# Eight tiles of a CIN layer grouped 1, 1, 1, 1, 2, 2 in place of 1, 1, 1, 2, 3

## The chip, the cores and the metric

One Trainium2 chip, all 8 cores. Each core runs the same program on 64 of the 512 batch rows and has its own copy of tables and weights; no core waits for another. The time is in microseconds on the device, that of the slowest core.

## What is computed

A recommendation model: 39 embeddings of 16 numbers per batch row, three cross layers (CIN), and a tower of three dense layers. The reference, cut to what matters:

```python
e = stack([tbl_f[ids[:, f]] for f in range(39)], axis=1)      # (512, 39, 16)
x0 = xk = e
for W in (f0, f1, f2):                                         # 39*39x128, 128*39x128, 128*39x128
    z = einsum('bfd,bgd->bfgd', x0, xk).reshape(b, f * g, d)
    xk = einsum('bpd,pm->bmd', z, W)
    outs.append(xk)
h = concatenate([concatenate(outs, axis=1).sum(-1), dense_ctx], axis=1)
h = maximum(h @ W_top1 + b_top1, 0)
h = maximum(h @ W_top2 + b_top2, 0)
y = h @ W_top3
```

## The kernel before

**Tiles and groups.** A core's 64 batch rows are 8 tiles of 8 rows; with 16 numbers per embedding a tile has 128 columns (`P`). Layer 2 runs tile by tile. The preparation of x and layer 1 run by groups of tiles, `GROUP_TILES = (1, 1, 1, 2, 3)`: group 0 is tile 0, and so on, group 3 is tiles 3 and 4, group 4 is tiles 5, 6 and 7. A group is prepared while the tiles of the group before it are in layer 2.

**x of a group.** GpSimd fetches rows of the tables with indirect DMAs into `xg` (L357). A gather brings 120 rows, 40 features times 3 batch rows; a group of 1, 2 or 3 tiles needs 3, 6 or 8 of them (`GATHERS`), 23 in all. Gather i waits until gather i - 2 has landed, from the seventh on. The first 9 (`EARLY`) stand ahead of everything else on GpSimd; the others stand between its additions, as the table `LATE` says: in tile 0 two behind the first addition and one behind each of the next four, in tile 1 two behind each of four.

Layer 1 needs x twice: `one_side`, with every feature repeated over three blocks of rows, and the same shifted by 0 to 20 features, three shifts at a time, in seven steps (`ZB`). For groups 0 to 2 (`DIRECT = 3`) TensorE makes both: `spread(g)` (L743, six matmul records) spreads the gathered rows into PSUM, ScalarE copies that to `one_side` (`one_side_out`, L404), and seven `shift(g, k)` (L752) give the shifted forms, which VectorE reads in PSUM. `spread` of group g is issued ahead of tile g - 1's first bank. For groups 3 and 4 x goes through DRAM: SyncE waits for the group's gathers, writes xg into `x_other` and `x_one` (`write_x`, L304), waits for these writes, and reads them back in the two forms (`read_x`, L319, L327).

**Layer 1 of a group.** `turn(g)` (L664) transposes `one_side` in TensorE, one matmul per tile; ScalarE copies it to `xs` (`turn_out`, L410), the scales of layers 2 and 3. For a group from DRAM ScalarE also copies `one_side` to PSUM (`one_copy_out`, L416). VectorE multiplies the forms in seven `products` (L516), TensorE sums them in seven `layer1` matmuls (L675) into `c_ps`, ScalarE and VectorE split the result into a high and a low part (L420, L521).

**Layer 2 of a tile.** Ten banks j of up to four features; each is three matmuls of 512 columns (L699, L700, L703) into one of four PSUM banks (`y_ps`). A bank of kind A is scaled by ScalarE in four instructions (`multiply`, L431) and added up by GpSimd (L379, then L388 into `part`); a bank of kind D is scaled and added by VectorE (L544, L548). VectorE adds the two sums of tile t in tile t + 1 (`add_halves`, L562, at bank 5, tile 0's at bank 6) and makes `cur2` (L589, bank 7); TensorE then forms the gram matrix of tile t (L717) after bank 9 of tile t + 1. Layer 3 and the tower follow behind tile 7.

**What sets the order.** It is written by hand: each engine runs its own program, and tables of slots say at which bank a step stands. A slot counts banks from the first bank of a group, so slot 12 of group 3 is bank 2 of tile 4. `TURN_SLOTS`, `PRODUCT_SLOTS`, `L1_SLOTS` and `C_SLOTS` have an entry for each group but the last, for what is done for the next one. ScalarE turns out (and copies) one slot behind TensorE's `turn`. `SHIFT_SLOTS` places the shifts of a direct group at banks 1 and 2. The weights of layer 3 (`w2`, in the place of `w1`) are loaded by a DMA that ScalarE issues at the end of its tile 3 (`W2_TILE`, L473); the tower's weights (`tops`) by SyncE behind the last group's reads (L339).

The steps that the change reaches: `turn` (L655 on), `spread` (L736 on), `one_to` (L253), `gather` (L352), the loops of `scalar` (L453 on), `vector` (L609 on) and `tensor` (L764 on).

Of the kernel before, what the change touches and what calls it, by code (L numbers as in the profile page):

```python
# [13 lines left out]
P = 128  # L14
# [10 lines left out]
N2 = H2 // P  # L25


GROUP_TILES = (1, 1, 1, 2, 3)
NG = len(GROUP_TILES)
FIRST_TILE = [sum(GROUP_TILES[:g]) for g in range(NG)]  # L30
GROUP_OF = [g for g in range(NG) for _ in range(GROUP_TILES[g])]
CMAX = max(GROUP_TILES) * P

# [5 lines left out]
ROWS = KB * NF  # L39
ZB = -(-(NP // 2 + 1) // KB)  # L40
# [7 lines left out]
SHIFTED = KB * ZB - 1 + ROWS  # L48
GATHERS = [-(-BT * t // R) for t in GROUP_TILES]
FIRST_GATHER = [sum(GATHERS[:g]) for g in range(NG)]  # L50
NGATHER = sum(GATHERS)
FREE = GATHERS[0] + GATHERS[1]
FLIGHT = 2
EARLY = 9
LATE = ((2, 1, 1, 1, 1), (2, 2, 2, 2))
assert EARLY + sum(map(sum, LATE)) == NGATHER


# [12 lines left out]
LOW_BEFORE_C = 3  # L71
LOW_SLOTS = (0, 0, 0, 2, 2, 3, 4)
WARM = 19
DIRECT = 3
SHIFTS_AHEAD = 3
SHIFT_BANK = 512 // P
SHIFT_SLOTS = (1, 1, 1, 1, 2, 2, 2)


PRODUCT_SLOTS = ((3, 3, 4, 4, 5, 5, 6), (3, 3, 4, 4, 5, 5, 6), (4, 4, 4, 5, 5, 6, 6),  # L80
                 (10, 11, 12, 13, 14, 15, 16))
L1_SLOTS = ((5, 5, 6, 7, 7, 8, 8), (5, 5, 6, 7, 7, 8, 8), (5, 5, 6, 7, 7, 8, 8),
            (12, 13, 14, 15, 16, 17, 17))
C_SLOTS = (8, 8, 8, 18)
TURN_SLOTS = (8, 8, 2, 8)

Z1_SLOT = 1
HALVES = (6,) + (5,) * (TILES - 2)
# [32 lines left out]
def build(nc, table, rows, pairs, f1, f2, top, top_row, top_last, dense, constants, out):  # L121
    with ExitStack() as ctx:
# [3 lines left out]
        def psum(name, shape):  # L126
            return ctx.enter_context(nc.psum_tensor(name, shape, F32))

        def sem(name):
            return ctx.enter_context(nc.semaphore(name))  # L130


        x_one = [nc.dram_tensor(f"x_one{g}", (KB, NF, R * GATHERS[g] * D), F32, kind="Internal").ap()
                 if g >= DIRECT else None for g in range(NG)]
        x_other = [nc.dram_tensor(f"x_other{g}", (COPIES, NP, R * GATHERS[g] * D), F32, kind="Internal").ap()
                   if g >= DIRECT else None for g in range(NG)]

# [36 lines left out]
        t_ps = psum("t_ps", [P, 512])  # L174
        m_ps = psum("m_ps", [P, 2, 512])
# [19 lines left out]
        landed = [sem(f"landed{i}") for i in range(NGATHER)]  # L195
        one_written = [sem(f"one_written{g}") if g >= DIRECT else None for g in range(NG)]
        other_written = [sem(f"other_written{g}") if g >= DIRECT else None for g in range(NG)]
        one_in = [sem(f"one_in{g}") if g >= DIRECT else None for g in range(NG)]
        other_in = [[sem(f"other_in{g}_{h}") for h in range(2)] if g >= DIRECT else None for g in range(NG)]
        one_spread = sem("one_spread")  # L200
# [9 lines left out]
        turned_out = sem("turned_out")  # L210
# [32 lines left out]
        def cols(g):  # L243
            return GROUP_TILES[g] * P

# [6 lines left out]

        def one_to(g):  # L253

            return m_ps[0:ROWS, 0, g * P:(g + 1) * P]

        def h1_to(h):

# [18 lines left out]
        def wait_gathered(eng, g):  # L277

            for i in range(FIRST_GATHER[g], FIRST_GATHER[g] + GATHERS[g]):
                eng.wait_ge(landed[i], 16)  # L280
# [70 lines left out]
        def _(pool):  # L351
# [12 lines left out]
            pool.wait_ge(index_done, 1)  # L364
            gather(0, EARLY)
            gathers = EARLY

            for tile in range(TILES):
# [4 lines left out]
                for a in range(1, n):  # L373
# [6 lines left out]
                                            ALU.add).then_inc(add_done, 1)  # L380
                    if tile < len(LATE):
                        gather(gathers, LATE[tile][a - 1])
                        gathers += LATE[tile][a - 1]
                pool.wait_ge(add_done, done + n - 1)
# [8 lines left out]
        def _(act):  # L393
# [59 lines left out]
            for tile in range(TILES):  # L453
# [3 lines left out]
                for j in range(NBANK):  # L457
                    s = (tile - FIRST_TILE[g]) * NBANK + j
                    if g + 1 < NG and s == C_SLOTS[g]:
                        c_high_out(g + 1)  # L460
                    if KINDS[tile][j] == "A":
                        multiply(tile, j)
                    if tile >= 2 and j == GRAM_READ:
                        gram_read(tile - 2)
                    if g + 1 < NG and s == TURN_SLOTS[g] + 1:
                        turn_out(g + 1)
# [25 lines left out]
        def _(dve):  # L492
# [116 lines left out]
            for tile in range(TILES):  # L609
                g = GROUP_OF[tile]  # L610
                for j in range(NBANK):
# [5 lines left out]
                    if g + 1 < NG:  # L617
                        for k in range(ZB):
                            if PRODUCT_SLOTS[g][k] == s:
                                products(g + 1, k)  # L620
                        if s == C_SLOTS[g]:
                            c_low_out(g + 1)
# [28 lines left out]
        def _(pe):  # L651
# [84 lines left out]
            def spread(g):  # L736

                wait_gathered(pe, g)
                run = GATHERS[g] * D
                for n in range(R):  # L740
                    width = min(run, cols(g) - n * run)
                    first = FIRST_GATHER[g] * D
                    last = nc.tensor.matmul(one_to(g)[:, n * run:n * run + width], spread_rows[:, n, :],  # L743
                                            xg[:, first:first + width], start=(n == 0), stop=(n == R - 1),
                                            skip_group_check=True)
                last.then_inc(one_spread, 1)
# [18 lines left out]
            for tile in range(TILES):  # L765
                g = GROUP_OF[tile]
                if 0 < tile and tile + 1 < DIRECT:
                    spread(tile + 1)
                for j in range(NBANK):
# [8 lines left out]
                    if g + 1 < NG:  # L778
                        if s == TURN_SLOTS[g]:
                            turn(g + 1)  # L780
# [131 lines left out]
```

## Time and profile before

| | us |
|---|---|
| median of 3 runs (128.36 to 128.57) | 128.53 |
| the profiled execution | 127.28 |
| its span, first to last instruction, on the slowest core | 125.7 |
| spans of the 8 cores | 123.0 to 125.7 |
| TensorE busy | 107.7 (86%) |
| VectorE busy | 76.3 (61%) |
| GpSimd busy | 72.2 (57%) |
| ScalarE busy | 59.8 (48%) |

The profile is of core 1. All instants below are counted from its first instruction. TensorE's rows overlap: a matmul's recorded time holds its way through the array, so that the distance of two starts tells what one costs. In tile 7 a bank of three matmuls begins 0.69 us after the one before it. TensorE, VectorE and ScalarE carry a tile together, so busy shares alone do not tell which one is waited for; the chain and the idle times in front of the instructions do.

### The profile page before, as it was taken

What the parts mean: (1) busy time and instruction counts of PE and PEld (TensorE: products, weight loads), DVE (VectorE), ACT (ScalarE), POOL (GpSimd) and SP (SyncE); (2) the same over time, 40 slices, a digit from 0 to 9 for tenths busy, and PEclk for the clock granted to TensorE, in tenths of its full rate; (3) what the DMA queues carried; (4) which work ended last, traced back from release to release, by engine and by line L of the source; (5) the groups of instructions that cost most, each with busy time, mean ns of one, the idle gap of its engine ahead of it and who ended that gap; (6) DMA issues with size and microseconds to landing.
All of it is one profiled execution on the core that took longest, in us unless ns stands there. A gap on an engine that the chain in (4) does not pass through costs nothing.

```text
span 125.7 us, 2545 instructions; the slowest of 8 cores (123.0 to 125.7 us)
## 1 busy us (share of the span) xinstructions
PE 107.7 (86%) x566; PEld 87.9 (70%) x566; DVE 76.3 (61%) x237; ACT 59.8 (48%) x203; POOL 72.2 (57%) x68
## 2 busy tenths in 40 slices
PE   5943797999999770999399999999999999889893
PEld 5932696888887530777278687678868687569791
DVE  0003636995856880260994999958997999930001
ACT  0006234995755461133048775448859859510110
POOL 0287204299899882898982885445695985800000
PEclk9999559999999998559959999999999999999975
DMA  0972793000000338200326999950000000000000
GB/s 16 228 259 39 231 299 128 6 5 5 2 2 8 74 41 250 59 5 2 74 64 141 269 301 393 380 223 4 0 3 0 5 3 0 3 0 5 0 0 0
DMA packets 6111, 11.09 MB, mean 88 GB/s; under 512 B 2147, under 2 KB 5195, under 8 KB 5713
## 3 DMA queue, kind: packets, MB, share of 16 engines
q1 hardware_dynamic: 4943, 7.07, 20.2%
q10 hardware_dynamic: 418, 3.68, 8.2%
q0 software_dynamic: 736, 0.18, 1.9%
q8 instruction: 5, 0.08, 0.3%
q14 instruction: 9, 0.07, 0.2%
HBM read 10.18 MB, written 0.74 MB: 87 GB/s over the span
## 4 chain that ended last, share of the span: by engine, by line
PE 55%; DMA 17%; issue 11%; DVE 7%; POOL 6%; ACT 1%; DVEq 1%; SPq 0%; ACTq 0%; POOLq 0%
PE y_ps L699 11%; PE y_ps L703 10%; PE y_ps L700 10%; DMA xg<-table,index 8%; PE c_ps L675 8%; DVE part L548 5%; POOL xg L357 5%; DMA one_side<-x_one 4%; PE y_ps L804 4%; PE m_ps L717 3%; DMA rows_sb<-rows 3%; DMA x_one<-xg 3%; PE t_ps L724 2%; PE y_ps L724 2%; PE m_ps L752 1%
## 5 line engine op out<-in xcount | busy, mean ns | idle before, releaser
L431 ACT ACTIVATE scaled<-y_ps,xs 128x128 f32<-128x128 f32 x164 | 46.7, 374 | 22.5 <-PE y_ps L703 18.1
L548 DVE SCALAR_TENSOR_TENSOR part<-y_ps,xs,part 128x128 f32<-128x128 f32 x132 | 37.5, 341 | 9.2 <-PE y_ps L703 8.5
L699 PE MATMUL y_ps<-w_hi,c_hi 128*128 128x512 f32 x80 | 38.1, 477 | 0.9 <-DVE part L548 0.9
L379 POOL TENSOR_TENSOR pool_sum<-pool_sum,scaled 128x512 f32<-128x512 f32 x24 | 31.1, 1297 | 7.3 <-ACT scaled L431 5.2
L357 POOL DMA_INDIRECT xg<-table,index x23 | 23.9, 1041 | 17.4 <-DMA xg<-table,index 13.0
L703 PE MATMUL y_ps<-w_hi,c_lo 128*128 128x512 f32 x80 | 32.1, 401 | 0.0
L700 PE MATMUL y_ps<-w_lo,c_hi 128*128 128x512 f32 x80 | 32.0, 400 | 0.0
L699 PEld LDWEIGHTS y_ps<-w_hi,c_hi 128*128 128x128 f32 x80 | 15.9, 199 | 5.9 <-issue 2.3
L675 PE MATMUL c_ps<-zp,ws 117*128 117x128 f32 (+2 forms) x70 | 17.9, 371 | 2.0 <-DVE zp L516 2.0
L703 PEld LDWEIGHTS y_ps<-w_hi,c_lo 128*128 128x128 f32 x80 | 15.7, 197 | 3.7 <-issue 0.4
L700 PEld LDWEIGHTS y_ps<-w_lo,c_hi 128*128 128x128 f32 x80 | 15.8, 198 | 3.4 <-issue 0.2
L675 PEld LDWEIGHTS c_ps<-zp,ws 117*128 117x128 f32 x70 | 13.0, 217 | 4.4 <-issue 2.4
L379 POOL TENSOR_TENSOR pool_sum<-scaled 128x512 f32<-128x512 f32 x8 | 10.8, 1348 | 7.4 <-ACT scaled L431 7.0
L562 DVE TENSOR_TENSOR half<-part 128x256 f32<-128x256 f32 x7 | 6.1, 878 | 6.0 <-POOL part L388 6.0
L399 ACT CAST w_hi<-w 128x512 fp32r<-128x512 f32 (+1 forms) x10 | 5.5, 608 | 4.4 <-DMA w<-f 4.4
L732 PE MATMUL y_ps<-scaled 128*128 128x128 f32 x38 | 6.2, 342 | 1.5 <-DVE scaled L593 1.5
L732 PEld LDWEIGHTS y_ps<-scaled 128*128 128x128 f32 x38 | 6.1, 256 | 1.4 <-issue 1.4
L600 DVE TENSOR_TENSOR ws<-orders 117x896 f32<-117x896 f32 x1 | 1.1, 1093 | 9.8 <-DMA orders<-pairs 9.8
L717 PE MATMUL m_ps<-xd,cur 128*128 128x320 f32 x16 | 6.3, 475 | 0.9 <-DVE cur L589 0.9
L496 DVE TENSOR_TENSOR w_lo<-w,w_hi 128x512 fp32r<-128x512 f32 (+1 forms) x10 | 6.4, 673 | 0.9 <-ACT w_hi L399 0.9
L544 DVE TENSOR_SCALAR part<-y_ps,xs 128x128 f32<-128x128 f32 x16 | 4.8, 344 | 3.0 <-PE y_ps L703 3.0
L388 POOL TENSOR_TENSOR part<-pool_sum 128x256 f32<-128x256 f32 x8 | 5.9, 739 | 1.3 <-POOL pool_sum L379 1.2
(70 smaller groups left out, 90.4 us busy)
## 6 DMA issues: line engine op xcount, KB each, us to landing
w<-f ACTq DMA_DIRECT2D x1, 2496.0 KB, 12.6
tops<-top SPq DMA_DIRECT2D x1, 1280.0 KB
w<-f SPq DMA_DIRECT2D x1, 1216.0 KB, 9.4
orders<-pairs ACTq DMA_DIRECT2D x1, 819.0 KB
w<-f SPq DMA_DIRECT2D x1, 768.0 KB, 6.4
other_side<-x_other SPq DMA_DIRECT2D x1, 702.0 KB
other_side<-x_other SPq DMA_DIRECT2D x1, 526.5 KB
w<-f SPq DMA_DIRECT2D x1, 512.0 KB, 8.9
```

Source lines behind the costliest of these rows:

```text
L357: nc.gpsimd.indirect_dma_start(xg[:, i * D:(i + 1) * D], None, table, bass.IndirectOffsetOnAxis(ap=index[:, i:i + 1], axis=0)).then_inc(la ...
L379: nc.gpsimd.tensor_tensor(pool_sum[:, a % 2, :], before, scaled[:, u, a, :], ALU.add).then_inc(add_done, 1)
L431: nc.scalar.activation(scaled[:, tile % 2, a, i * M:(i + 1) * M], y_ps[:, (tile * NBANK + j) % YB, i * M:(i + 1) * M], ACT.Copy, scale=xs[ ...
L496: nc.vector.tensor_tensor(w1_lo[:, w], w1[:, w], w1_hi[:, w].bitcast(F32), ALU.subtract).then_inc(w1_low, 1)
L548: nc.vector.scalar_tensor_tensor(out=to, in0=y, scalar=x, in1=to, op0=ALU.mult, op1=ALU.add).then_inc(stt_done, 1)
L562: nc.vector.tensor_tensor(half[:, u, :, :], part[:, u, 0:2, :], part[:, u, 2:4, :], ALU.add).then_inc(half_done, 1)
L675: nc.tensor.matmul(c_ps[:, 0:cols(g)], ws[:, k, :], zp[:, i % ZRING, 0:cols(g)], start=(k == 0), stop=(k == ZB - 1)).then_inc(l1_step, 1)
L699: nc.tensor.matmul(to, hi, w1_hi[:, w], start=True, stop=False)
L700: nc.tensor.matmul(to, hi, w1_lo[:, w], start=False, stop=False)
L703: nc.tensor.matmul(to, lo, w1_hi[:, w], start=False, stop=True).then_inc(y_ready, 1)
L717: nc.tensor.matmul(to, cur2[:, u, :], x, start=(tile < TILES - 1), stop=True).then_inc(gram_ready, 1)
L732: nc.tensor.matmul(y_ps[:, i % YB, 0:P], scaled[:, 0, 0, 0:P], scaled[:, 0, 0, 0:P], start=True, stop=True)
```

## The change

The tiles are grouped 1, 1, 1, 1, 2, 2. Group 3 is tile 3 alone and is a direct one (`DIRECT = 4`): spread and shifted by TensorE. Groups 4 (tiles 4 and 5) and 5 (tiles 6 and 7) go through DRAM. With 3, 3, 3, 3, 6 and 6 there are 24 gathers, one more; 10 are early, and of the others one stands behind each addition of tiles 0, 1 and 2 and behind the first of tile 3. `spread` of groups 2 and 3 writes to a free quarter of `t_ps`, and waits for `turned_out` of the group before. The slot tables get an entry. Line numbers of the changed kernel are 2 higher from L258 to L738 and 5 higher from there on.

```diff
-GROUP_TILES = (1, 1, 1, 2, 3)
+GROUP_TILES = (1, 1, 1, 1, 2, 2)
...
-EARLY = 9
-LATE = ((2, 1, 1, 1, 1), (2, 2, 2, 2))
+EARLY = 10
+LATE = ((1, 1, 1, 1, 1), (1, 1, 1, 1), (1, 1, 1, 1), (1, 0, 0, 0))
...
-DIRECT = 3
+DIRECT = 4
...
-PRODUCT_SLOTS = ((3, 3, 4, 4, 5, 5, 6), (3, 3, 4, 4, 5, 5, 6), (4, 4, 4, 5, 5, 6, 6),
-                 (10, 11, 12, 13, 14, 15, 16))
+PRODUCT_SLOTS = ((3, 3, 4, 4, 5, 5, 6), (3, 3, 4, 4, 5, 5, 6), (3, 3, 4, 4, 5, 5, 6),
+                 (4, 4, 4, 5, 5, 6, 6), (10, 11, 12, 13, 14, 15, 16))
...
-TURN_SLOTS = (8, 8, 2, 8)
+TURN_SLOTS = (8, 8, 8, 2, 8)
...
         def one_to(g):
 
-            return m_ps[0:ROWS, 0, g * P:(g + 1) * P]
+            if g < 2:
+                return m_ps[0:ROWS, 0, g * P:(g + 1) * P]
+            return t_ps[0:ROWS, (ZB - SHIFT_BANK) * P:(ZB - SHIFT_BANK + 1) * P]
...
             def spread(g):
 
                 wait_gathered(pe, g)
+                if g >= 2:
+
+                    pe.wait_ge(turned_out, g)
```

`L1_SLOTS` and `C_SLOTS` get an entry in the same way, a copy of the direct groups' one. Three places show what moves. The first is TensorE at the start of tile 1 and in tile 2; `turned_out` is ScalarE's count of the groups in `xs`, `one_in3` and `one_in4` say that a group's `one_side` has been read back. Before:

```order
L743 MATMUL m_ps<-xg,consts 117x48 [waits landed6,landed7,landed8]
...
L699 MATMUL y_ps<-w1_hi,c_hi 128x512 [waits mul_done]
L700 MATMUL y_ps<-w1_lo,c_hi 128x512
L703 MATMUL y_ps<-w1_hi,c_lo 128x512
L664 MATMUL t_ps<-consts,one_side 128x39 [waits one_in3,turned_out]
L664 MATMUL t_ps<-consts,one_side 128x39
L699 MATMUL y_ps<-w1_hi,c_hi 128x512 [waits stt_done]
```

And now, the start of tile 1 and then banks 1 to 3 of tile 2:

```order
L748 MATMUL t_ps<-xg,consts 117x48 [waits landed6,landed7,landed8,turned_out]
...
L757 MATMUL m_ps<-one_side,consts 117x128 [waits one_out]
L757 MATMUL m_ps<-one_side,consts 117x128 x3
L701 MATMUL y_ps<-w1_hi,c_hi 128x512 [waits mul_done]
L702 MATMUL y_ps<-w1_lo,c_hi 128x512
L705 MATMUL y_ps<-w1_hi,c_lo 128x512
L757 MATMUL t_ps<-one_side,consts 117x128 [waits turned_out]
L757 MATMUL t_ps<-one_side,consts 117x128 x2
L701 MATMUL y_ps<-w1_hi,c_hi 128x512 [waits stt_done]
```

Where the transposes of a group from DRAM stood behind bank 2 of tile 2, shifts stand; those transposes now stand behind bank 2 of tile 3, and `spread` has one wait more.

The second place is GpSimd in tile 1, between the `part` of tile 0 and that of tile 1. Before:

```order
L379 TENSOR_TENSOR pool_sum<-scaled 128x512 [waits mul_done,add_done]
L357 DMA xg<-table,index 120x16 [waits landed13]
L357 DMA xg<-table,index 120x16 [waits landed14]
L379 TENSOR_TENSOR pool_sum<-pool_sum,scaled 128x512 [waits mul_done,add_done]
L357 DMA xg<-table,index 120x16 [waits landed15]
L357 DMA xg<-table,index 120x16 [waits landed16]
L379 TENSOR_TENSOR pool_sum<-pool_sum,scaled 128x512 [waits mul_done,add_done]
```

And now, in tiles 1, 2 and 3 (the last three rows):

```order
L381 TENSOR_TENSOR pool_sum<-scaled 128x512 [waits mul_done,add_done]
L359 DMA xg<-table,index 120x16 [waits landed13]
L381 TENSOR_TENSOR pool_sum<-pool_sum,scaled 128x512 [waits mul_done,add_done]
L359 DMA xg<-table,index 120x16 [waits landed14]
L381 TENSOR_TENSOR pool_sum<-pool_sum,scaled 128x512 [waits mul_done,add_done]
...
L390 TENSOR_TENSOR part<-pool_sum 128x256 [waits add_done,half_done]
L381 TENSOR_TENSOR pool_sum<-scaled 128x512 [waits mul_done,add_done]
L359 DMA xg<-table,index 120x16 [waits landed21]
```

The last gather stood in tile 1, behind its last addition; it now stands in tile 3, behind its first.

The third place is ScalarE in tile 3, around the load of the layer 3 weights. Before:

```order
L431 ACTIVATE scaled<-y_ps,xs 128x128 x3
L410 COPY xs<-t_ps 128x3x39 [waits turned]
L416 COPY t_ps<-one_side 117x384 [waits one_in4]
L473 DMA w1<-f2 128x4992 [waits w1_high,w1_low]
L431 ACTIVATE scaled<-y_ps,xs 128x128 [waits y_ready,turned_out,add_done]
```

And now:

```order
L412 COPY xs<-t_ps 128x2x39 [waits turned]
L418 COPY t_ps<-one_side 117x256 [waits one_in4]
L433 ACTIVATE scaled<-y_ps,xs 128x128 [waits y_ready,turned_out,add_done]
...
L422 CAST c_hi<-c_ps 128x256 [waits l1_step]
L433 ACTIVATE scaled<-y_ps,xs 128x128 [waits y_ready,turned_out,add_done]
L433 ACTIVATE scaled<-y_ps,xs 128x128 x3
L475 DMA w1<-f2 128x4992 [waits w1_high,w1_low]
L433 ACTIVATE scaled<-y_ps,xs 128x128 [waits y_ready,turned_out,add_done]
```

The load stood right behind the copy that waits for the last group's `one_side`; it now stands behind the banks of tile 3, and the last group's copy stands in tile 4.

## Rows read from the trace of the kernel before

**Rows 1.** The page's slices of 3.14 us: TensorE busy and its granted clock, in tenths.
```profile
PE   5943797999999770999399999999999999889893
PEclk9999559999999998559959999999999999999975
```

**Rows 2.** Chain that ended last, in order of time: start us, us, what.
```profile
12.23 7.97 DMA xg<-table,index
...
39.47 2.29 DMA xg<-table,index
...
42.24 3.15 DMA x_one<-xg
45.45 4.75 DMA one_side<-x_one
...
54.99 1.60 PE c_ps L675 x4
...
75.84 0.65 PE c_ps L675 x2
```

**Rows 3.** TensorE in order of time: start us, us, what, [idle before <-releaser].
```profile
31.25 0.71 PE L743 MATMUL m_ps<-xg,consts 120*117 120x48 f32 x6
31.80 0.48 PE L699 MATMUL y_ps<-w_hi,c_hi 128*128 128x512 f32 x1
...
43.18 0.78 PE L717 MATMUL m_ps<-xd,cur 128*128 128x320 f32 x2 [0.90 <-DVE cur L589]
43.55 0.63 PE L699 MATMUL y_ps<-w_hi,c_hi 128*128 128x512 f32 x1
...
50.44 0.41 PE L664 MATMUL t_ps<-consts,one_side 39*128 39x39 f32 x2 [4.17 <-DMA one_side<-x_one]
...
61.95 1.10 PE L675 MATMUL c_ps<-zp,ws 117*128 117x256 f32 x4 [1.95 <-DVE zp L516]
...
64.19 1.09 PE L699 MATMUL y_ps<-w_hi,c_hi 128*128 128x512 f32 x1
...
73.36 0.63 PE L699 MATMUL y_ps<-w_hi,c_hi 128*128 128x512 f32 x1
...
85.20 0.64 PE L699 MATMUL y_ps<-w_hi,c_hi 128*128 128x512 f32 x1
...
92.88 0.64 PE L699 MATMUL y_ps<-w_hi,c_hi 128*128 128x512 f32 x1
...
100.55 0.63 PE L699 MATMUL y_ps<-w_hi,c_hi 128*128 128x512 f32 x1
```

**Rows 4.** ScalarE and its DMA issues in order of time, same columns.
```profile
32.15 0.22 ACT L410 COPY xs<-t_ps 128x39 f32<-128x39 f32 x1
...
43.02 0.22 ACT L410 COPY xs<-t_ps 128x39 f32<-128x39 f32 x1
...
72.80 0.36 ACTq L473 DMA_DIRECT2D w<-f  x1
```

**Rows 5.** GpSimd in order of time, same columns.
```profile
41.36 1.52 POOL L379 TENSOR_TENSOR pool_sum<-scaled 128x512 f32<-128x512 f32 x1
43.06 0.99 POOL L357 DMA_INDIRECT xg<-table,index  x1 [0.18 <-ACT scaled L431]
...
45.55 1.30 POOL L379 TENSOR_TENSOR pool_sum<-pool_sum,scaled 128x512 f32<-128x512 f32 x1
```

**Rows 6.** VectorE in order of time, same columns.
```profile
38.55 1.13 DVE L548 SCALAR_TENSOR_TENSOR part<-y_ps,xs,part 128x128 f32<-128x128 f32 x4
...
60.01 0.43 DVE L562 TENSOR_TENSOR half<-part 128x256 f32<-128x256 f32 x1 [4.56 <-POOL part L388]
```

**Rows 7.** DMA issues: out<-in, engine, KB, us from issue to landing.
```profile
w<-f ACTq DMA_DIRECT2D x1, 2496.0 KB, 12.6
...
w<-f SPq DMA_DIRECT2D x1, 512.0 KB, 8.9
```

**Rows 8.** Stretch: us, PE, PEld, DVE, ACT, POOL busy, granted clock, DMA share, GB/s.
```profile
76.00:78.00 2.00, 2.00 (x9) 1.41 (x8) 2.00 (x7) 1.20 (x5) 0.63 (x2) 1.00 1.07 431
```

More of the change, by code:

```diff
@@ L77 @@
 SHIFT_SLOTS = (1, 1, 1, 1, 2, 2, 2)
-PRODUCT_SLOTS = ((3, 3, 4, 4, 5, 5, 6), (3, 3, 4, 4, 5, 5, 6), (4, 4, 4, 5, 5, 6, 6),
-                 (10, 11, 12, 13, 14, 15, 16))
+PRODUCT_SLOTS = ((3, 3, 4, 4, 5, 5, 6), (3, 3, 4, 4, 5, 5, 6), (3, 3, 4, 4, 5, 5, 6),
+                 (4, 4, 4, 5, 5, 6, 6), (10, 11, 12, 13, 14, 15, 16))
 L1_SLOTS = ((5, 5, 6, 7, 7, 8, 8), (5, 5, 6, 7, 7, 8, 8), (5, 5, 6, 7, 7, 8, 8),
-            (12, 13, 14, 15, 16, 17, 17))
-C_SLOTS = (8, 8, 8, 18)
-TURN_SLOTS = (8, 8, 2, 8)
+            (5, 5, 6, 7, 7, 8, 8), (12, 13, 14, 15, 16, 17, 17))
+C_SLOTS = (8, 8, 8, 8, 18)
+TURN_SLOTS = (8, 8, 8, 2, 8)
 Z1_SLOT = 1
```

## The prediction, as it was written before the changed kernel ran

> **What bounds the kernel now.** I read the page's slices first [rows 1]: TensorE is busy nearly throughout, but weak in three slices between 44 and 66 us, and its granted clock is halved beside them. Then the chain of waits [rows 2] and TensorE's rows in order of time [rows 3]. They show one cause: in tile 2 TensorE comes to the transposes of group 3 (tiles 3 and 4) at 46.3 us and sits idle 4.17 us, until `one_side` has come back from DRAM at 50.2. The chain runs from the last gather of that group (issued 39.47, landed 41.8) over a write (to 45.4) and a read (to 50.2): 8.4 us for a round trip of two tiles. After it TensorE runs at 1.2 GHz, half its clock, until about 56.6 [rows 1]. A second stall, of 1.95 us, ends at 61.95. It is GpSimd's: with two gathers per add in tile 1 it has the `part` of tile 1 ready only at 59.9; VectorE waits 4.56 us for that with its last products behind it [rows 6], and TensorE waits for these. Tile 2 lasts 20.64 us (43.55 to 64.19), tile 1 11.75 (31.80 to 43.55). A tile without layer 1 takes 7.7 us (92.88 to 100.55) [rows 3].
>
> **The change, in TensorE's time.** I walk from tile to tile in the trace and stop at the start of tile 6, since tiles 6 and 7 and the tower are the same code afterwards.
>
> *Start of tile 1: +1.15.* The spreading of tile 2's x (31.25) now waits for `turned_out` of group 1, which ScalarE writes from 32.15 to 32.37, behind four multiplications [rows 4]. TensorE loses 31.25 to 32.4.
>
> *End of tile 1: -0.90 +0.65 +0.55.* The first gram matmul waited 0.90 us for `cur2` of tile 0. GpSimd sets that, with 15 gathers ahead of it before and after, so it stays where it is and hides 0.9 of the shift. Then comes the new spreading of tile 3. It waits for `turned_out` of group 2: at 43.02 before [rows 4], now 44.2 to 44.4, while gram ends at 43.8: 0.65. Its matmuls are those of tile 2's, 0.55 (31.25 to 31.80 [rows 3]). Tile 2 starts at 45.0, 1.45 late.
>
> *Tile 2: -9.65.* Nothing in it waits for DRAM any more; it has seven shifts and a layer 1 of 128 columns, the very work of tile 1. Tile 1's banks end at 42.3 (43.18 less 0.90), 10.5 us after its start [rows 3]; with gram 11.0, against 20.64. What is late next is GpSimd. From 41.36 each of its tiles costs four adds (1.5, then 1.3 each), four gathers (0.99 and 0.18 ahead of each [rows 5]) and a `part` of 0.75: 11.0 us. So `part` of tile 1 is there at 52.3. VectorE comes to it 6.75 us into the tile (38.55 in tile 1 [rows 6]), at 51.8, half a microsecond early, and TensorE does not notice, since it needs the product behind it only at 54.1. Tile 3 starts at 56.0.
>
> *Tile 3: +2.6.* Its own work is 7.45 us (the 7.67 of tile 6 less 0.2 that TensorE waits there). It takes over a layer 1 of 256 columns: seven steps at 0.43, two thirds of the 0.65 of 384 columns [rows 2], 3.0. Transposes 0.35: 10.8. These stand at bank 2, at 58.1 us, and need group 4 back from DRAM. Its last gather, number 17, goes out at 48.0; 2.3 for landing and 8.4 for the round trip [rows 2] give 58.7, a stall of 0.7. Another 0.3 is for VectorE, which waits for `part` of tile 2 (63.3). So 11.75 against 9.17 (64.19 to 73.36). Tile 4 starts at 67.75.
>
> *Tile 4: -4.25 + S.* Layer 1 of 384 columns leaves it: 7.6 as in tile 6, against 11.84 (73.36 to 85.20). But behind its bank 8, at 74.0, stand the transposes of group 5, and S is their wait.
>
> *Tile 5: +5.4.* It takes a layer 1 of 256 columns: 10.4 instead of 7.68, and another 2.7 if TensorE resumes at half clock as it did after the 4.17 us. There the work up to 56.6 cost that much more: two steps of layer 1 took 1.60 [rows 2] and not 0.86, three banks 1.28 each and not 0.69, the transposes a bit. Over all tiles layer 1 costs the same as before, since its columns are the same.
>
> All together: 1.45 - 9.65 + 2.6 - 4.25 + 5.4 + S = **-4.45 + S**, or -7.15 + S if the clock stays up.
>
> **S, the disputed term.** The last gather of group 5, number 23, now follows the first add of tile 3, and that follows `part` of tile 2: 63.35, add to 65.0, gather from 65.2, landed 67.5. A round trip as undisturbed as group 3's ends at 75.9: S = 1.9, the lower bound. But ScalarE issues the load of the layer 3 weights, 2496 KB, at the end of tile 3. Before, it stood behind ScalarE's own wait for the last group's `one_side`, and went out at 72.80 [rows 4], when that had been read. Now the wait ahead of it is the one for group 4, which has landed long ago, and the load goes out behind the multiplications of bank 8, at about 68.1: 0.6 us behind the writes of group 5. It took 12.6 us to land, with `tops` still ahead of it, and the DMA engines were full meanwhile [rows 7, 8]. I take its data to run from about 71 to 78.5. The writes (3.15 us to landing, so 71) get through just ahead; the reads, issued at 70.8, run beside it. How the engines share is seen only at the start of the kernel: the first 512 KB of weights took 8.9 us to land beside the load of `orders` [rows 7], and a gather took 7.97 us beside the weight loads where an undisturbed one takes 2.29 [rows 2]. So a small transfer beside a big one comes in when the big one is nearly through. `one_side` then lands 1.5 us behind the load's data, at 80: **S = 6.0**. Upper end: the load's data catch the second write, which `one_side`'s read waits for. Then the read follows the load: 78.5 + 4.75 and up to a microsecond more, 84.5, S = 10.5.
>
> The Trainium skill ("DMA: Bandwidth & Descriptors", section on queues, rings and completion order) says that each DMA engine takes turns between queues, but drains a group of descriptors from one before it switches. By that rule the load, with eight rows per engine, could pass the reads in one turn; the landing would be at the late side of the forecast, about 82, and the time 132. No row here shows the turns of one engine.
>
> With S = 6.0 the sum is +1.55. The profiled execution took 127.28 us (its span 125.7 and 1.6 around it) and would take 128.8. The median of the three runs is 128.53, 1.25 above the profiled one; the difference carries over: **130.1 us**.
>
> **Rivals.**
> *The load does not hurt* (0.27). `one_side` returns at about 76, S is 1.9 and the clock falls for half as long: -4.45 - 1.35 + 1.9 = -3.9, **124.6 us**. For it: reads and load are on queues of their own, and the read is issued before the load's data flow. Against it: the 7.97 us gather. Break-even is a landing at 78.5 (S = 4.45).
> *The load catches the write too* (0.15). S = 10.5: +6, **134.5 us**. It decides if the load's data start less than 2.5 us after its issue, or if GpSimd is a microsecond later than reckoned.
> *The first stall is not removed but moved to tile 3.* Group 4's round trip ends at 58.7 against 58.1. If it comes 2 us late, tile 4 starts 2 us later; but then the load is later too, against the same gather 23, and S falls by about as much. It stays within the cases above.
>
> **How the numbers follow.** The forecast, a landing between 78.7 and 82: 0.50, 128.8 to 132.5. A landing between 76.5 and 78.7, between the cases: 0.08, 125.5 to 128.8. Low rival 0.27, high rival 0.15. The range from 124.0 to 134.3 leaves out about one in ten at each side. A measurement of this kernel can tell 0.2%, 0.26 us, from no change. Faster: 0.27 and most of the 0.08, 0.34. Same: the stretch of 0.5 us around break-even, 0.07. Slower: 0.59.
>
> **What would show it.** The 4.17 us in tile 2 gone, and tile 3 starting at 56, a microsecond more or less: the first half is right. Idle times of 1.15 and 0.65 ahead of the spreadings of tiles 2 and 3, released by ScalarE. Gather 23 issued at 65 by GpSimd, the load at 68 by ScalarE. A wait of 4 to 8 us for `one_side` ahead of the last transposes in tile 4, with the clock at half behind it: the forecast; under 2 us: the low rival; the write landing over 4 us after its issue: the high one. It is wrong altogether if GpSimd does not keep its 11 us per tile, since the meeting of load and round trip hangs on 1 us.

## The result, and the profile after

The changed kernel took **132.5 us** (median of 4 runs, 132.07 to 133.06) against 128.44 (128.31 to 128.57) for the kernel before on the same chip: a ratio of 1.032, 95% interval 1.028 to 1.036. It is slower by 4.1 us. The forecast was slower by 1.6. Some executions of a kernel run slower, mostly with the cores of one die at a lower granted clock; the medians below are of all executions, the ratios leave the slow ones out.

The profiled execution took 132.07 us; the span of its slowest core, core 4, is 130.5. The page's slices are now 3.26 us each. TensorE's busy share and granted clock, in tenths:

```profile
PE   5923897996999899997989900099999999998983
PEclk9997579999999999999999996557999999999995
```

The weak slices between 44 and 66 us of [rows 1] are gone. In their place stands one hole, three slices empty between 75 and 85 us in a row that was full there, with the clock at half beside it.

TensorE in order of time (start us, us, what, [idle before <-releaser]); the rows answer to [rows 3]:

```profile
32.49 0.77 PE L748 MATMUL t_ps<-xg,consts 120*117 120x48 f32 x6 [1.10 <-ACT xs L412]
...
44.69 0.77 PE L748 MATMUL t_ps<-xg,consts 120*117 120x48 f32 x6 [0.57 <-ACT xs L412]
...
55.91 0.63 PE L701 MATMUL y_ps<-w_hi,c_hi 128*128 128x512 f32 x1
...
58.33 0.31 PE L666 MATMUL t_ps<-consts,one_side 39*128 39x39 f32 x2
...
61.67 1.10 PE L677 MATMUL c_ps<-zp,ws 117*128 117x256 f32 x4 [0.75 <-DVE zp L518]
...
66.60 1.10 PE L677 MATMUL c_ps<-zp,ws 117*128 117x256 f32 x4 [0.45 <-DVE zp L518]
...
68.42 0.58 PE L701 MATMUL y_ps<-w_hi,c_hi 128*128 128x512 f32 x1
...
84.81 0.40 PE L666 MATMUL t_ps<-consts,one_side 39*128 39x39 f32 x2 [9.89 <-DMA one_side<-x_one]
...
98.55 0.64 PE L701 MATMUL y_ps<-w_hi,c_hi 128*128 128x512 f32 x1
```

Tile 3 starts at 55.91 where it had started at 64.19, tile 4 at 68.42 (73.36), both ahead of before. Then the last transposes wait 9.89 us for `one_side`, and tile 6 starts at 98.55 where it had started at 92.88 [rows 3]: 5.67 late. The rest of the program gives 0.87 back (31.95 us to the end of the span against 32.8), so 4.8 are left, the difference of the two profiled executions.

What the wait is made of stands in the chain that ended last (start us, us, what), around the hole:

```profile
54.21 5.26 DMA xg<-table,index
...
66.41 3.98 DMA xg<-table,index
70.47 10.33 DMA x_other<-xg
80.87 0.30 SPq L321
81.26 3.20 DMA one_side<-x_one
```

and in the DMA issues of ScalarE and SyncE on the same core (same columns as TensorE's):

```profile
68.21 0.36 ACTq L475 DMA_DIRECT2D w<-f  x1
```

```profile
50.55 0.36 SPq L306 DMA_DIRECT2D x_other<-xg  x1
...
70.84 0.59 SPq L306 DMA_DIRECT2D x_one<-xg  x1
80.87 0.30 SPq L321 DMA_DIRECT2D other_side<-x_other  x1
```

The load is issued at 68.21. The last gather, under way since 66.41, lands after 3.98 us instead of 2.29 [rows 2]. The writes of group 5, issued at 70.47 and 70.84, take some 10 us instead of 3.15 [rows 2], and only then does the read go out, which takes 3.2 us.

What the queues moved meanwhile, between 71 and 78 us (queue, kind: packets, MB, share of 16 engines). q10 is ScalarE's and carries the load, q1 SyncE's and carries the writes:

```profile
q10 hardware_dynamic: 104, 2.08, 91.4%
q1 hardware_dynamic: 40, 0.02, 0.8%
```

In seven microseconds 40 packets of the writes got through. Between 79 and 81, the load being nearly done, 520 did:

```profile
q1 hardware_dynamic: 520, 0.19, 34.8%
q10 hardware_dynamic: 5, 0.02, 2.4%
```

On cores 0 and 3, where the writes went out closer to the load, the two queues moved packets about one for one: between 71 and 75 us 58 of the load and 55 of the writes on core 0, 63 and 59 on core 3.

A kernel of eight cores ends with its slowest, so I took the same rows from every core. Start times in us; the writes count as landed when SyncE issues the read that waits for them:

| core | first write | load | read | wait before the last transposes | span |
|---|---|---|---|---|---|
| 0 | 66.95 | 67.06 | 79.42 | 10.30 | 130.2 |
| 1 | 65.60 | 67.11 | 68.37 | 8.70 | 128.2 |
| 2 | 64.81 | 67.09 | 67.64 | 5.92 | 125.5 |
| 3 | 67.34 | 67.19 | 79.03 | 9.81 | 129.8 |
| 4 | 70.47 | 68.21 | 80.87 | 9.89 | 130.5 |
| 5 | 65.39 | 66.77 | 68.13 | 6.42 | 125.8 |
| 6 | 67.55 | 66.95 | 77.14 | 8.61 | 128.0 |
| 7 | 67.78 | 68.64 | 70.49 | 7.92 | 129.0 |

On cores 1, 2, 5 and 7 the writes were issued 0.86 to 2.3 us ahead of the load and landed in 2.7 to 2.8 us. On cores 0, 3, 4 and 6 they came between 0.11 us ahead of it and 2.26 behind, and took 9.6 to 12.5 (all counted from the first of the two writes; on core 7 the second one, 0.50 ahead of the load, escaped too). Even where they escaped, the wait is 5.9 to 8.7 us.

### The profile page after: what moved, and what is told of

It is laid out like the page before. It is cut to its first block, busy times and chain, and to the rows that moved or that the text cites. A ratio compares the mean times of both kernels' runs of the same rounds, so it can differ in the third digit from the quotient of the medians.

```text
span 130.5 us, 2670 instructions; the slowest of 8 cores (125.5 to 130.5 us)
## 1 busy us (share of the span) xinstructions
PE 107.2 (82%) x600; PEld 88.9 (68%) x600; DVE 76.5 (59%) x246; ACT 60.4 (46%) x206; POOL 73.6 (56%) x69
## 4 chain that ended last, share of the span: by engine, by line
PE 41%; DMA 29%; POOL 15%; issue 9%; DVE 2%; ACT 2%; POOLq 0%; SPq 0%; DVEq 0%; ACTq 0%
DMA xg<-table,index 16%; DMA x_other<-xg 8%; PE y_ps L701 8%; PE y_ps L702 7%; POOL xg L359 7%; PE y_ps L705 7%; POOL pool_sum L381 6%; PE c_ps L677 4%; PE y_ps L809 3%; DMA rows_sb<-rows 3%; PE m_ps L719 2%; DMA one_side<-x_one 2%; PE t_ps L726 2%; PE y_ps L726 2%; ACT scaled L433 1%
## 5 line engine op out<-in xcount | busy, mean ns | idle before, releaser
L701 PE MATMUL y_ps<-w_hi,c_hi 128*128 128x512 f32 x80 | 37.1, 464 | 0.2 <-DVE part L550 0.2
L359 POOL DMA_INDIRECT xg<-table,index x24 | 25.0, 1040 | 15.7 <-DMA xg<-table,index 9.6
L705 PE MATMUL y_ps<-w_hi,c_lo 128*128 128x512 f32 x80 | 31.5, 393 | 0.0
L381 POOL TENSOR_TENSOR pool_sum<-scaled 128x512 f32<-128x512 f32 x8 | 11.4, 1419 | 15.2 <-ACT scaled L433 14.6
L677 PE MATMUL c_ps<-zp,ws 117*128 117x128 f32 (+1 forms) x84 | 17.7, 323 | 1.2 <-DVE zp L518 1.2
L677 PEld LDWEIGHTS c_ps<-zp,ws 117*128 117x128 f32 x84 | 14.1, 199 | 3.9 <-issue 2.0
L666 PE MATMUL t_ps<-consts,one_side 39*128 39x39 f32 x8 | 1.8, 270 | 9.9 <-DMA one_side<-x_one 9.9
L666 PEld LDWEIGHTS t_ps<-consts,one_side 39*128 39x128 f32 x8 | 1.1, 157 | 12.0 <-issue 12.0
```

Source lines behind the costliest of these rows:

```text
L359: nc.gpsimd.indirect_dma_start(xg[:, i * D:(i + 1) * D], None, table, bass.IndirectOffsetOnAxis(ap=index[:, i:i + 1], axis=0)).then_inc(la ...
L381: nc.gpsimd.tensor_tensor(pool_sum[:, a % 2, :], before, scaled[:, u, a, :], ALU.add).then_inc(add_done, 1)
L677: nc.tensor.matmul(c_ps[:, 0:cols(g)], ws[:, k, :], zp[:, i % ZRING, 0:cols(g)], start=(k == 0), stop=(k == ZB - 1)).then_inc(l1_step, 1)
L701: nc.tensor.matmul(to, hi, w1_hi[:, w], start=True, stop=False)
L705: nc.tensor.matmul(to, lo, w1_hi[:, w], start=False, stop=True).then_inc(y_ready, 1)
```

## The experiments

The theory: the load, now issued beside group 5's round trip, is what TensorE waits for, because small transfers crawl as long as a big one is under way that began before them. The rivals: the gathers one per add are themselves what makes group 5 late; it is the size of the load's packets, or any load at that place, that does it.

**e1_load_late: the load at the end of tile 4.**

```diff
-W2_TILE = 3
+W2_TILE = 4
```

> The changed kernel with the load of the layer 3 weights issued by ScalarE at the end of tile 4 instead of tile 3, which is behind its copy that waits for group 5's one_side. Theory (the load delays the round trip of group 5): the writes land 3 us after their issue on every core, the last transposes wait 2 to 3 us in place of 5.9 to 10.3, and the time is near 124.6 us, 4 below the kernel before. Rival (the round trip is late for a reason of its own, 8 cores going through DRAM at once): the waits stay above 6 us and the time above 131.

124.77 us (median of 6, 122.89 to 134.27), ratio 0.961 (0.955 to 0.968). Counted as in the table, all writes landed in 2.8 to 2.9 us; two cores had no wait for `one_side`, the longest wait was 3.33. With the load gone from the place, some 8 us are gone. What is left of the change is 4 to 5 us faster than the kernel before.

**e2_before_load_early: the kernel before, with the load in tile 2, behind bank 6.**

```diff
-                if tile == W2_TILE:
+                    if tile == 2 and j == 6:
...
```

> The kernel before, its grouping and gathers untouched, with the load of the layer 3 weights issued in tile 2 behind bank 6 (at about 58.7 us instead of 72.8), just ahead of the round trip of group 4. Theory: the load's data, from about 61 to 68, hold back the write of x (issued at 60.8, landed 2.9 us later before) by 4 to 7 us and so the read; the transposes of group 4, which waited at most 0.3 us at 72.2, wait 4 to 6 us, and the time rises by 4 to 8 us. Rival (the load matters only together with the new grouping): within 1 us of 128.5.

135.04 us, ratio 1.049 (1.045 to 1.053): the early load alone makes the old kernel slower too. It did so one link further up than expected. The slowest core's last gather, and SyncE's first write, which waits for it:

```profile
58.89 0.98 POOL L357 DMA_INDIRECT xg<-table,index  x1 [0.30 <-ACT scaled L431]
```

```profile
68.58 0.32 SPq L304 DMA_DIRECT2D x_other<-xg  x1
```

The load was issued at 58.49 there, 0.4 us ahead of the gather, and the gather took 9.7 us to land. On the other cores it went out 0.3 to 2.9 us behind the load and took 6.5 to 9.6, where the kernel before has 2.4 to 2.6. The write, 10 us behind the load's issue, took 3.3.

**e3_load_mid: the changed kernel, the load in tile 4 behind bank 4.**

```diff
-                if tile == W2_TILE:
+                    if tile == 4 and j == 4:
...
```

> The changed kernel with the load issued in tile 4 behind bank 4, at about 72.5 us, 2 us behind the end of group 5's writes. It separates the two things that the load can hold back. My forecast's reckoning (reads beside the load are held until the load is nearly through): no write lands later than 4 us after its issue, but the last transposes still wait about 6 us or more, 130 to 132 us. Rival (only the write is hurt, or a read already issued gets its data ahead of the load): a wait of 2 to 4 us, 125 to 127 us.

126.71 us (median of 5, 124.35 to 129.18; no ratio is given). Writes of 2.7 to 2.8 us, waits of 0 to 1.66. The slowest core: ScalarE's issue, the wait, and the load's row in the page (KB, us to landing):

```profile
73.71 0.36 ACTq L474 DMA_DIRECT2D w<-f  x1
```

```profile
77.61 0.28 PE L665 MATMUL t_ps<-consts,one_side 39*128 39x39 f32 x2 [1.61 <-DMA one_side<-x_one]
```

```profile
w<-f ACTq DMA_DIRECT2D x1, 2496.0 KB, 17.3
```

The read of `one_side` began at 71.67, 2 us ahead of the load, and was back within 5.9 us; in e1_load_late, with no load under way, the same core took 5.7 (71.82 to 77.52). It was the load that took longer: 15.0 to 18.5 us over the eight cores, where the changed kernel has 9.6 to 13.1. Its queue moved its first packet only 3.8 to 5.0 us after the issue; in the changed kernel it did so after 0.8 to 2.2. In this run, too, what began first was served first.

**e4_gathers_early: the changed kernel, its last gathers sooner.** Gather 23 goes out in tile 2, the load stays at the end of tile 3.

```diff
-LATE = (..., (1, 1, 1, 1), (1, 0, 0, 0))
+LATE = (..., (1, 2, 1, 1), (0, 0, 0, 0))
```

> The changed kernel with the last gather moved from tile 3 to tile 2 (two behind the second addition of tile 2, one behind the others), so that it is issued near 64 instead of 66.4 us; the load stays at the end of tile 3. If what decides is whether the write of x is ahead of the load's data, all 8 cores now write in time (landing in about 3 us) and the last transposes wait 5 to 7 us, as on the cores where the write escaped: about 129.5 to 130.5 us. Rival (the load holds back the whole trip whatever its start): the wait stays at 8 to 10 us and the time at 132.

131.73 us, ratio 1.024 (1.019 to 1.029). Now the writes escaped on all eight cores (2.7 to 2.9 us), and the waits stayed at 5.6 to 8.1 us: this is the forecast's own case, with no caught write in it, and it costs more than the forecast said. Core 4, SyncE's issue of the read and what it delayed:

```profile
69.42 0.31 SPq L329 DMA_DIRECT2D one_side<-x_one  x1
```

```profile
84.11 0.40 PE L666 MATMUL t_ps<-consts,one_side 39*128 39x39 f32 x2 [8.07 <-DMA one_side<-x_one]
```

The load was issued at 69.05 on that core, 0.37 us ahead of this read, which was seen 14.7 us later; [rows 2] has 4.75 for it. Its queues between 77 and 81 us, same columns as above:

```profile
q10 hardware_dynamic: 51, 1.02, 77.1%
q1 hardware_dynamic: 52, 0.12, 13.3%
```

51 packets of the load against 52 of SyncE's queue: one for one. But one of the load holds 20 KB (1.02 MB in 51) and one of SyncE's some 2 KB, so what SyncE issued advances at the load's pace. Other cores show the same: 68 to 64 on core 0 (74 to 79 us), 72 to 71 on core 5 (72 to 77).

**f1_load_small_rows: the load in pieces of 1248 bytes.** If packets take turns one for one, small ones should let the reads through sooner. The pieces lie in DRAM with 64 bytes of padding between them, so that they stay apart; the same bytes are moved.

```diff
-                    act.dma_start(w2[:], f2).then_inc(w2_in, 16)
+                    act.dma_start(w2[:].rearrange("p (a k) -> p a k", a=16), f2[:, :, 0:NF * M // 16]).then_inc(w2_in, 16)
...
-        "f2": by_rows(inputs["L0_rec_f2"], NF),
+        "f2": np.pad(by_rows(inputs["L0_rec_f2"], NF).reshape(P, 16, -1), ((0, 0), (0, 0), (0, 16))),
```

> The changed kernel with the load at its place (end of tile 3) and of the same bytes, but its rows of 19,968 B cut into 16 pieces of 1,248 B (the source is laid out with gaps, so that the pieces can't join). Theory (the DMA engines take one packet of each queue in turn, so that what a small transfer loses is the length of the other queue's packets): the writes of x land 4 to 6 us after their issue instead of up to 12, the last transposes wait 3 to 6 us on the slowest core, 127.5 to 130 us. Rival (the engines share by bytes, or the load is served as a whole once it has begun): waits of 8 to 10 us as in the changed kernel, 132 us.

131.27 us, ratio 1.027 (1.020 to 1.035). Three waits fell to about 4 us (3.96, 4.08, 4.29), the other five stayed at 5.6 to 7.95, and the time with them. The load itself now took 19.6 us:

```profile
w<-f ACTq DMA_DIRECT2D x1, 2496.0 KB, 19.6
```

The reads took 8.9 to 12.5 us instead of the 10.9 to 14.7 of e4_gathers_early. Part of that is that they began later behind the load: counted from the load's issue, the last transposes started after 12.9 us at the median, against 14.4 there. Of caught writes this run says next to nothing. Every first write went out ahead of the load, the only write behind it did so by 0.15 us (core 7), and it landed in 3.1 us.

The queues on the slowest core, core 3, whose reads were issued at 70.54 to 72.78. Between 73 and 75 us SyncE's queue moved nothing; between 79 and 81 both moved:

```profile
q10 hardware_dynamic: 378, 0.47, 86.7%
```

```profile
q1 hardware_dynamic: 238, 0.33, 58.1%
q10 hardware_dynamic: 237, 0.30, 45.7%
```

So with rows a sixteenth as long the counts are one for one again, once both queues move, and that stretches the load. What the turns do not explain is the stretch ahead of them, some 4 us in which reads already issued moved no packet; in e1_load_late, with no load under way, SyncE's queue moved 157 packets of them between 69 and 70 us on core 1, within 2 us of their issue at 68.07 and 68.63. The sharing by turns is a reading of these counts; no view shows the turns of one DMA engine.

**g1_half_load: half the load there, half at the end of tile 4.**

```diff
-                if tile == W2_TILE:
+                if tile in (W2_TILE, W2_TILE + 1):
...
-                    act.dma_start(w2[:], f2).then_inc(w2_in, 16)
+                    part_of = slice((tile - W2_TILE) * (NF * M // 2), (tile - W2_TILE + 1) * (NF * M // 2))
+                    act.dma_start(w2[:, part_of], f2[:, part_of]).then_inc(w2_in, 16)
...
-            pe.wait_ge(w2_in, 16)
+            pe.wait_ge(w2_in, 32)
```

> The kernel after with its load of w2 in two halves of 1.25 MB: one at the end of tile 3, where the whole load stood, one at the end of tile 4. If the last transposes wait because the transfer of the last group's shares stands beside the load, the dose counts: each half takes some 6 to 6.5 us by itself, so the first is through about 5 us sooner, and the waits of the last transposes on one_side, 5.9 to 10.3 us on the cores now, fall to some 1 to 6 us on the cores whose write escaped; the time would be 127.5 to 129.5 us. If the wait comes from any load of whatever size that is issued there (the write caught by it once, and then late), or from the gathers being late, it stays at 6 to 10 us and the time at 131.5 to 132.5 us.

128.43 us, ratio 0.998 (0.995 to 1.000). The waits are 3.2 to 7.4 us, where they were 5.9 to 10.3: with half the bytes both ends of that spread are about 2.8 us lower. The dose counts. The longest wait is on core 0, where the write was still caught, as on core 1. SyncE's write and the read that waited for it:

```profile
67.59 0.44 SPq L306 DMA_DIRECT2D x_one<-xg  x1
75.47 0.30 SPq L321 DMA_DIRECT2D other_side<-x_other  x1
```

7.9 us for this write, against 12 on the same core with the whole load.

Core 6 shows the border within one core. The two writes are issued 0.37 us apart, and the load, at 67.69, falls between them:

```profile
67.43 0.32 SPq L306 DMA_DIRECT2D x_other<-xg  x1
67.80 0.44 SPq L306 DMA_DIRECT2D x_one<-xg  x1
70.02 0.30 SPq L321 DMA_DIRECT2D other_side<-x_other  x1
76.51 0.31 SPq L329 DMA_DIRECT2D one_side<-x_one  x1
```

The read of 70.02 waits for the first write alone: issued 0.26 us ahead of the load, it was through in 2.6 us. The read of 76.51 waits for the second: issued 0.11 us behind the load, it took 8.7.

**f4_before_gathers: the gathers one per add, alone, in the kernel before.**

```diff
-LATE = ((2, 1, 1, 1, 1), (2, 2, 2, 2))
+LATE = ((2, 1, 1, 1, 1), (1, 1, 1, 1), (1, 1, 1, 1))
```

> The kernel before with one part of the change alone: its 23 gathers spread one behind each addition (14 late ones in tiles 0, 1 and 2), its grouping as it was. The wait of 4.17 us in tile 2 stays; the GpSimd stall of 1.95 us behind it goes, with its slow clock, 3 us. But the last gather of group 4 moves from 58 to about 63 us, and its round trip of 11 us ends near 76, where the transposes of group 4 come at 69 or so: a new wait of 5 to 8 us. Theory: 130 to 133 us, so that the spread gathers need the new grouping. Rival (the stall of GpSimd was what cost, the trip is hidden): 125.5 to 127 us.

134.43 us, ratio 1.044 (1.039 to 1.050). TensorE on the slowest core:

```profile
49.96 0.41 PE L664 MATMUL t_ps<-consts,one_side 39*128 39x39 f32 x2 [3.78 <-DMA one_side<-x_one]
...
77.42 0.51 PE L664 MATMUL t_ps<-consts,one_side 39*128 39x39 f32 x3 [9.57 <-DMA one_side<-x_one]
```

The old stall in tile 2 stays, and a second one of 6.8 to 10.6 us comes at the last group. Its last gather goes out later (SyncE's first write at 66.38, in the kernel before at 60.76), while TensorE needs it at 67.8. No load is in this: ScalarE issues it at 78.23. This half of the change, by itself, is slower for its late gathers alone.

**f5_old_gathers: the spread tile alone.** e1_load_late with gathers two per add as before.

```diff
-LATE = ((1, 1, 1, 1, 1), (1, 1, 1, 1), (1, 1, 1, 1), (1, 0, 0, 0))
+LATE = ((1, 1, 1, 1, 1), (2, 2, 2, 2), (1, 0, 0, 0))
```

> The new grouping with the load late (as in the run before that took 124.8 us), but the gathers as before: two behind each addition of tile 1, the last behind the first of tile 2. Theory: part of tile 1 is late again, near 60 us in place of 52.4, and tile 2 with it by 4 to 6 us; 128 to 130 us. Rival (GpSimd's lag is absorbed, since later tiles have no gathers then): 124.5 to 126 us.

127.79 us (median of 10), ratio 0.993 (0.989 to 0.996). No core waits for `one_side`; instead TensorE waits for VectorE, which waits for GpSimd's `part`:

```profile
60.66 0.30 PE L666 MATMUL t_ps<-consts,one_side 39*128 39x39 f32 x1 [5.72 <-DVE zp L518]
```

So one gather per add is worth 3 to 4 us (127.8 to 124.8 by the medians, 0.993 to 0.961 by the ratios) once the load is out of the way, and costs 5.7 in the kernel before.

**f6_best and g2_load_behind_reads: versions that beat both kernels.** f6_best is e1_load_late with two more edits: gather 23 in tile 2, and tile 2's spread in a PSUM area of its own, so that it no longer waits for ScalarE.

```diff
-LATE = (..., (1, 1, 1, 1), (1, 0, 0, 0))
+LATE = (..., (1, 1, 1, 1), (1, 2, 1, 1))
-            if g < 2:
+            if g < 3:
                 return m_ps[0:ROWS, 0, g * P:(g + 1) * P]
-                if g >= 2:
+                if g >= 3:
                     pe.wait_ge(turned_out, g)
```

> The new grouping with three things mended: the load at the end of tile 4, behind the wait for group 5's one_side; the last gather in tile 2 instead of tile 3; and the spreading of tile 2 in its old place in PSUM, without the wait for turned_out (1.1 us at the start of tile 1, of which 0.9 was hidden at its end). The residual wait of 0 to 3.3 us of the last transposes goes: 122 to 124 us, 0.96 of the kernel before or a little under.

123.7 us, ratio 0.960 (0.954 to 0.966); no core waits for `one_side`. By the ratios it is not told apart from e1_load_late (0.961), so no gain of the two edits is shown.

g2_load_behind_reads is f6_best with the load issued by SyncE, on the queue of the reads and behind them:

```diff
+            sp.wait_ge(w1_high, NBANK)
+            sp.wait_ge(w1_low, NBANK)
+            sp.dma_start(w2[:], f2).then_inc(w2_in, 16)
...
-                if tile == W2_TILE:
...
-                    act.dma_start(w2[:], f2).then_inc(w2_in, 16)
```

> f6_best (load at the end of tile 4, gathers one per add) with one thing moved: the load is issued by SyncE on its own queue, behind the reads of the last group, instead of by ScalarE. By the theory a load that begins behind the reads hurts nobody, and here it is behind them by the order of one queue, whichever tile ScalarE has reached: no wait on one_side on any core and the time of f6_best, 122 to 124 us. A rival: the load now begins some us sooner than at the end of tile 4 and meets the tops' loads or the spread tiles' reads behind it on that queue; then the later layers wait for tops and the time is 125 us or more.

123.99 us, ratio 0.961 (0.956 to 0.966): the same as f6_best within the measurement. SyncE and then TensorE on the slowest core:

```profile
68.77 0.30 SPq L321 DMA_DIRECT2D other_side<-x_other  x1
69.32 0.31 SPq L329 DMA_DIRECT2D one_side<-x_one  x1
69.69 0.42 SPq L321 DMA_DIRECT2D other_side<-x_other  x1
70.26 0.39 SPq L343 DMA_DIRECT2D w<-f  x1
```

```profile
78.42 0.31 PE L664 MATMUL t_ps<-consts,one_side 39*128 39x39 f32 x2
```

In e4_gathers_early the load was issued at 69.05, 0.37 us ahead of `one_side`'s read, and the read took 14.7 us. Here it is issued 0.94 us behind that read, and nothing waits. How early the read is back is bounded best on core 2, whose transposes start without a wait 6.3 us after the read's issue (68.22 to 74.48). Bytes, stretch of time and neighbours are nearly the same; what differs is the order, and with it the queue, which this run does not tell apart. e3_load_mid does: there the load went out behind the reads on ScalarE's queue, and did not hurt them either (`one_side`'s read was 1.3 to 3.2 us ahead of it there).

## Why the prediction went wrong, step by step

The sign was right, and the time was within the range. The size was not: +4.1 us where +1.6 was forecast. The step that failed is the term S, the wait for group 5's `one_side`.

*Up to the start of tile 3: right; tile 3 itself was reckoned 0.8 us too short.* The 4.17 us stall is gone, tile 3 starts at 55.91 (forecast 56.0). The spreads wait 1.10 and 0.57 us for ScalarE (1.15 and 0.65). Group 4's transposes were forecast to wait 0.7 us and did not wait at all; TensorE lost 0.75 and 0.45 us on VectorE's `zp` in tile 3 instead. Tile 4 starts at 68.42, 0.67 later than forecast. The load goes out at 68.21 (forecast 68.1).

*GpSimd's pace: missed by 1.2 us on the slowest core.* The prediction gave each of its tiles 11.0 us and nothing for the gathers' landings. The slowest core shows what that left out:

```profile
54.21 0.99 POOL L359 DMA_INDIRECT xg<-table,index  x1 [0.18 <-POOL pool_sum L381]
...
60.30 0.99 POOL L359 DMA_INDIRECT xg<-table,index  x1 [1.23 <-ACT scaled L433]
...
63.81 0.74 POOL L390 TENSOR_TENSOR part<-pool_sum 128x256 f32<-128x256 f32 x1
...
66.41 0.99 POOL L359 DMA_INDIRECT xg<-table,index  x1 [0.19 <-POOL pool_sum L381]
```

The gather of 54.21 goes out behind group 4's writes and reads and lands after 5.26 us (the chain above) instead of 2.29, and the one two later waits 1.23 us. The row names ScalarE as its releaser; the chain, which runs through the landing, is what I go by. So gather 23 is issued at 66.41, not 65.2. It then takes 3.98 us to land and not 2.29. The load is not shown to be the cause of that: it was issued 1.8 us behind the gather, its queue moved no packet before 70.25, and in e4_gathers_early, on cores 2 and 6, the last gather took 3.9 us with the load 6.3 and 5.8 us behind it. The write goes out at 70.47, not 67.5, which is 2.3 us behind the load where 0.6 ahead was forecast.

*When the load's data start: the other half of it.* The high rival named two conditions: "if the load's data start less than 2.5 us after its issue, or if GpSimd is a microsecond later than reckoned". The second held on core 4 alone. On cores 0, 3 and 6 gather 23 was issued at 64.45 to 65.16, no later than the 65.2 of the forecast. There the load was early, issued at 66.95 to 67.19 where 68.1 was forecast. And the first condition held on all eight cores: the load's queue moved its first packet 0.8 to 2.2 us after the issue, where the prediction took 2.9 (68.1 to about 71). The forecast's lead of 0.6 us would have been enough, as the 0.86 and 0.50 of core 7's two writes show; 0.11 was not (core 0). What failed is that four of eight cores did not have it.

*S: the step that failed.* S = 6.0 was taken; the slowest core has 9.9, another 10.3. It failed in two ways. First, S was one number for one core, reckoned where margins of a microsecond decide, while the cores' gathers differ by 4 us (issued at 62.16 on core 5, 66.41 on core 4) and the time is that of the worst. With a chance of being caught on each core, the case that four of eight cores fell into deserved far more than 0.15. Second, even the uncaught case was too cheap: I let `one_side` land 1.5 us behind the end of the load's data, 0.7 us ahead of the landing of a load of 12.6 us. In e4_gathers_early the load took 14.6 us on core 4 and the transposes started 0.5 us behind its landing; over the eight cores they started between 0.3 us ahead of the landing and 2.7 behind. e4_gathers_early, where every write escaped, has waits of up to 8.1 us, and its time of 131.7 is the price of that case, not 130.1.

The high rival, in turn, was priced right in S (10.5 against 9.9 and 10.3) and too high in time (134.5), since other terms came out lower: tile 6 came 13.74 us after the transposes where 14.4 were reckoned, the stretch behind tile 6 gave back 0.87 us, and the median lay 0.43 above the profiled execution, not 1.25.

*The half clock: the mechanism right, its price 2.2 on the slowest core and not 2.7.* TensorE's granted clock fell during its idle time. Stretches of 2 us on core 4 (us; PE, PEld, DVE, ACT, POOL busy; granted clock, DMA share, GB/s):

```profile
76.00:78.00 2.00, 0.00 (x0) 0.00 (x0) 0.14 (x1) 0.27 (x2) 1.86 (x2) 1.00 0.81 295
78.00:80.00 2.00, 0.00 (x0) 0.00 (x0) 0.00 (x0) 0.00 (x0) 1.38 (x2) 0.87 0.72 223
80.00:82.00 2.00, 0.00 (x0) 0.00 (x0) 0.00 (x0) 0.00 (x0) 0.00 (x0) 0.50 0.12 15
```

From the transposes to the gram matmuls ahead of tile 6 it took 13.44 us (84.81 to 98.25); f6_best, where the clock stays up, took 11.25 (77.75 to 89.00 on core 7, and as much on every other). Over the eight cores of the changed kernel it took 12.9 to 14.1, so the price was 1.6 to 2.9.

*The account at tile 6*, forecast 94.43, measured 98.55: tile 4's start +0.67, its way to the transposes +0.25 (74.92 where 74.0 was reckoned), S +3.9, the rest of the way to tile 6 -0.7. Together that is 4.1 too late. Behind tile 6 the program gave back 0.87 that was not forecast, and the median lay 0.43 above the profiled execution and not 1.25. So 2.4 are left of it, 132.5 against 130.1: S was 3.9 us too small, other terms hid 1.5 of that by luck, and the time fell in the range with their help.

*The rule on queues.* The Trainium skill ("DMA: Bandwidth & Descriptors", section on queues, rings and completion order) says that a DMA engine takes turns between queues and drains a group of descriptors from one before it switches. The prediction's estimate from it was a landing at about 82 and a time of 132. That is near the 131.7 of e4_gathers_early, where the transposes started between 79.6 and 84.3. That the load passes in one turn does not agree with the counts, in which both queues moved packets side by side (23 of the load to 24 between 77 and 79 us and 28 to 28 between 79 and 81, on core 4 of e4_gathers_early). Equal counts do not tell turns of one from turns of equal groups.

*What stays open.* Why a transfer that began first is so well protected: for some 4 us the one behind it moves no packet (f1_load_small_rows, e3_load_mid), and no run here tells what it waits for.

## What to carry to other kernels

When a change pulls an engine forward, ask what that engine will issue sooner: here the change brought the start of tile 3 forward by 8 us, took away the wait that had kept a 2.5 MB load behind the last round trip, and put the last gather later. Load and round trip met, and it came back as a 10 us wait. Put a large load behind the small transfers that somebody waits for, by the order of one queue or by an engine's place in the program, and check it on every core, since a margin of half a microsecond on paper was lost on four of eight here. And the two halves of a change need not add up: one gather per add cost 5.7 us alone and gained 3 to 4 once the load was out of the way.

## What the runs showed of the hardware

- A small transfer that begins up to a few us behind a 2.5 MB load takes nearly as long as the load does: a write 9.6 to 12.5 us instead of 2.7 to 3.3, a read 10.9 to 14.7 instead of about 5, a gather 6.5 to 9.7 instead of about 2.5.
- One that began ahead of it is not hurt: writes from 0.26 us ahead (g1_half_load, core 6; 0.11 was caught in the changed kernel, core 0), reads from 0.9 us ahead on the load's own queue (g2_load_behind_reads) and 1.3 on another (e3_load_mid). It is the load that gives way, with 15.0 to 18.5 us instead of 9.6 to 13.1 (e3_load_mid). I had expected reads beside a load to suffer in either order.
- Once both queues move, they move packets about one for one, whether a packet of the load holds 20 KB (63 to 59, changed kernel, core 3) or 1248 bytes (237 to 238, f1_load_small_rows, core 3).
- The price follows the bytes: half the load took some 2.8 us off the waits at both ends. It follows the packets' size only weakly: pieces of 1248 bytes in place of rows of 20 KB took 2 to 3 us off the reads (1.4 at the median, counted from the load's issue) and stretched the load from 9.9 to 14.9 us (e4_gathers_early) to 17.4 to 19.6.
- Eight cores with the same program reach the same gather up to 4 us apart (62.16 to 66.41 us).
